# Linear attention: values projected and copied one turn later, and the square of the Newton step on ScalarE

## The edit

The values of a sequence are projected by TensorE one turn later, and copied by ScalarE one turn later. On VectorE the Newton step loses its first product: ScalarE squares the root behind the exponential into `w`, and VectorE multiplies that by the norm. The first projection of values also leaves the norm stage.

```diff
                     act.wait_ge(S["norm2"], 2 * b + 2)
                     a.activation(r, ss[:, 0, :], ACT.Ln, scale=2.0 ** 30).then_inc(S["r0"], 1)
-                    act.wait_ge(S["r0"], 2 * b + 1)
+                    act.wait_ge(S["r0"], 3 * b + 1)
                     a.activation(r, r, ACT.Exp, scale=-0.5).then_inc(S["r0"], 1)
+                    past(act, S["newton"], 2 * b)
+                    act.wait_ge(S["r0"], 3 * b + 2)
+                    a.activation(ss[:, 2, :], r, ACT.Square).then_inc(S["r0"], 1)
...
                         softplus(b - 1, 1 - p)
-                    if within(b, NB):
-                        values(b, p)
+                    if within(b - 1, NB):
+                        values(b - 1, 1 - p)
                     if within(b + 1, NB):
                         inv_norm(b + 1)
...
                     nw = S["newton"]
-                    dve.wait_ge(S["r0"], 2 * b + 2)
-                    v.tensor_tensor(w, norm2, r, ALU.mult).then_inc(nw, 1)
-                    dve.wait_ge(nw, 3 * b + 1)
-                    v.scalar_tensor_tensor(out=w, in0=w, scalar=-(2.0 ** 29), in1=r, op0=ALU.mult,
+                    dve.wait_ge(S["r0"], 3 * b + 3)
+                    v.scalar_tensor_tensor(out=w, in0=w, scalar=-(2.0 ** 29), in1=norm2, op0=ALU.mult,
                                            op1=ALU.mult).then_inc(nw, 1)
...
                     pe.wait_ge(S["lg"], NU - 1)
-                    values_of(0)
                     pe.wait_ge(S["onehot"], 2)
...
                         state(b - 2, p)
-                    if within(b + 1, NB):
-                        values_of(b + 1)
+                    if within(b, NB):
+                        values_of(b)
```

More of the change, by code:

```diff
@@ L1041, in norms @@
                     dve.wait_ge(S["sq"], b + 1)
-                    past(dve, S["r0"], 2 * b)
+                    past(dve, S["r0"], 3 * b)
                     v.tensor_reduce(norm2.rearrange("p (k h) -> p k h", k=K),
@@ L1049, in normalise @@
                     nw = S["newton"]
-                    dve.wait_ge(S["r0"], 2 * b + 2)
-                    v.tensor_tensor(w, norm2, r, ALU.mult).then_inc(nw, 1)
-                    dve.wait_ge(nw, 3 * b + 1)
-                    v.scalar_tensor_tensor(out=w, in0=w, scalar=-(2.0 ** 29), in1=r, op0=ALU.mult,
+                    dve.wait_ge(S["r0"], 3 * b + 3)
+                    v.scalar_tensor_tensor(out=w, in0=w, scalar=-(2.0 ** 29), in1=norm2, op0=ALU.mult,
                                            op1=ALU.mult).then_inc(nw, 1)
-                    dve.wait_ge(nw, 3 * b + 2)
+                    dve.wait_ge(nw, 2 * b + 1)
                     v.scalar_tensor_tensor(out=r, in0=w, scalar=1.5, in1=r, op0=ALU.add, op1=ALU.mult).then_inc(nw, 1)
-                    dve.wait_ge(nw, 3 * b + 3)
+                    dve.wait_ge(nw, 2 * b + 2)
                     past(dve, S["sp"], b - 1)
```

## The program it belongs to

```python
def _L1_attn_ref(x, W_qkv):
    ...
    b, n, dim = x.shape
    h = NUM_HEADS
    d = dim // h
    scale = d ** (-0.5)
    qkv = x @ W_qkv.T
    q, k, v = jnp.split(qkv, 3, axis=-1)
    ...
    q = jax.nn.softplus(_l2_normalize(q))
    k = jax.nn.softplus(_l2_normalize(k))
    kv = jnp.einsum('bhnd,bhnc->bhdc', k, v) * scale
    ksum = jnp.sum(k, axis=2) + EPS
    norm = 1.0 / jnp.einsum('bhnd,bhd->bhn', q, ksum)
    out = jnp.einsum('bhnd,bhdc,bhn->bhnc', q, kv, norm)
    return out.transpose(0, 2, 1, 3).reshape(b, n, dim)
```

## Baseline

| What | Value |
|---|---|
| Median of three runs | 671.04 us (670.39 to 673.04) |
| The profiled execution, its time | 670.88 us |
| The profiled execution, its span | 669.1 us |
| TensorE busy | 504.4 us (75%) |
| VectorE busy | 514.8 us (77%) |
| ScalarE busy | 481.5 us (72%) |
| Newton step's first product, L1051 on VectorE (128x128) | x16, mean 289 ns |
| Exponential of the roots, L615 on ScalarE (128x128) | x16, mean 310 ns |
| Copy of the values, L635 on ScalarE (128x512) | x16, mean 601 ns |

### Profiler output for the unedited kernel

One profiled execution on the slowest core, in us unless ns is written; L12 is line 12 of the kernel. 1 busy time (PEld: TensorE's weight loads), 2 busy tenths in 40 slices (PEclk: granted clock), 3 DMA queues, 4 the chain that ended last, 5 costly groups with the idle time before them and its releaser, 6 DMA issues.

```text
span 669.1 us, 18726 instructions
## 1 busy us (share of the span) xinstructions
PE 504.4 (75%) x5747; PEld 430.7 (64%) x5748; DVE 514.8 (77%) x1134; ACT 481.5 (72%) x1020; POOL 335.9 (50%) x353
## 2 busy tenths in 40 slices
PE   1267999999998999999202474898977999999900
PEld 0255777777777888888101463788876888889800
DVE  4988879899975767677299969889883776767738
ACT  2886888888887767677358875777773776767647
POOL 3600007777733767677400323777770476767720
PEclk9977999999999999999655567999999999999955
DMA  7999000343322434333350370333222244434257
GB/s 258 328 250 242 8 2 25 99 113 111 103 57 46 94 81 91 73 81 74 115 199 1 41 87 18 98 100 94 83 84 47 49 85 82 88 77 88 54 208 296
DMA packets 109950, 69.14 MB, mean 103 GB/s; under 512 B 79194, under 2 KB 93600, under 8 KB 109888
## 3 DMA queue, kind: packets, MB, share of 16 engines
q1 hardware_dynamic: 90048, 47.28, 27.5%
q0 software_dynamic: 19840, 21.07, 13.5%
HBM read 30.93 MB, written 33.18 MB: 96 GB/s over the span
## 4 chain that ended last, share of the span: by engine, by line
PE 49%; DVE 19%; ACT 14%; issue 9%; POOL 4%; DMA 2%; SPq 1%; ACTq 1%; POOLq 0%; DVEq 0%
PE bank L1193 13%; PE bank L1194 13%; PE bank L1195 12%; POOL experts_y L449 4%; PE bank L1310 3%; ACT tv L514 3%; ACT slots L523 3%; PE bank L1375 3%; ACT pt L671 2%; DVE stats L783 2%; PE bank L1361 2%; DVE h L1130 1%; DVE w L1166 1%; DVE x_sb L1173 1%; ACT h L679 1%
## 5 line engine op out<-in xcount | busy, mean ns | idle before, releaser
L449 POOL DMA_INDIRECT experts_y<-prob,ids x156 | 170.8, 1095 | 104.7 <-DVE prob L1136 57.9
L671 ACT ACTIVATE pt<-bank,b 128x256 f32<-128x256 f32 x312 | 122.6, 474 | 61.6 <-PE bank L1195 40.0
L438 POOL DMA_INDIRECT sorted_rows<-xn,pos x128 | 127.3, 995 | 39.4 <-issue 38.4
L1193 PE MATMUL bank<-w,h 128*128 x624 | 121.2, 218 | 6.3 <-DVE h L1130 4.6
L1194 PE MATMUL bank<-w,h 128*128 x624 | 118.6, 218 | 0.1
L1195 PE MATMUL bank<-w,h 128*128 x624 | 118.6, 218 | 0.0
L1193 PE MATMUL bank<-xgt,w 128*128 128x256 f16 x312 | 86.0, 276 | 5.4 <-DVE h L1128 2.9
L1194 PE MATMUL bank<-xgt,w 128*128 128x256 f16 x312 | 85.8, 275 | 0.0
L1195 PE MATMUL bank<-xgt,w 128*128 128x256 f16 x312 | 85.8, 275 | 0.0
L1126 DVE CAST h<-pt 128x512 f16<-128x512 f32 x78 | 35.4, 454 | 50.4 <-ACT pt L671 50.3
L1193 PEld LDWEIGHTS bank<-w,h 128*128 128x128 f16 x624 | 60.3, 97 | 16.5 <-issue 13.3
(11 more groups left out here) (200 smaller groups left out, 1492.1 us busy)
## 6 DMA issues: line engine op xcount, KB each, us to landing
sorted_rows<-slots SPq DMA_DIRECT2D x2, 5031.0 KB, 36.6
w<-experts_y SPq DMA_DIRECT2D x16, 512.0 KB, 7.6
x_sb<-in_L_attn_x SPq DMA_DIRECT2D x8, 512.0 KB, 6.0
h<-in_L_ffn_w SPq DMA_DIRECT2D x16, 256.0 KB
h<-in_L_ffn_W SPq DMA_DIRECT2D x16, 256.0 KB, 3.0
out<-x_sb SPq DMA_DIRECT2D x16, 256.0 KB, 2.9
experts_y<-prob,ids POOLq DMA_INDIRECT x156
w<-in_L_ffn_w POOLq DMA_DIRECT2D x16, 128.0 KB, 27.3
```

The source lines that it names most:

```text
L438: g.indirect_dma_start(rows_d[l][:, :], bass.IndirectOffsetOnAxis(pos[:, t:t + 1], 0), xn16[:, t, :], None).then_inc(L[l][f"scat{t % 4}"], 16)
L449: g.indirect_dma_start(y_d[l][:, :], bass.IndirectOffsetOnAxis(ids[:, r, t:t + 1], 0), y_sb[:, s % 4, t, :], None, bounds_check=NT * P - 1 ...
L671: a.activation(h32[:, g, c * TS:c * TS + TS], bank[:, 2 + 2 * (r % 2) + g, c * TS:c * TS + TS], ACT.Gelu if l == 0 else ACT.Relu, bias=b1[ ...
L1193: pe.matmul(out, left(0), right(0), start=start, stop=False)
```

## On the chip

The edit saved 0.95% of the run time.

The changed kernel takes 666.49 us (median of 6 runs, 663.72 to 667.39); the kernel before takes 672.04 us beside it (6 runs, 670.39 to 673.82). The ratio is 0.9905, with a 95% interval of 0.9888 to 0.9923. Run once more on another occasion, it took 665.89 us against 673.33 us, a ratio of 0.9881 (0.9866 to 0.9895). The forecast was 666.0 us.

What follows compares the result with a forecast made beforehand. A ring, ScalarE's value copy waiting for the kv product, was taken to bound linear attention. TensorE's waits of 4.3 and 1.2 us, 5.5 us, less 0.5 us for a new wait, led to 666.0 us, range 663.0 to 669.5 us.

Steps and rivals of the forecast that it cites:

- The turn would fall from 6.06 us to about 5.6 us: Linear attention's steady turns: opening the wait on the kv product shortens each turn from 6.06 us to about 5.6 us.
- TensorE's waits for the value copy would go whole: TensorE in linear attention: its 4.3 us of waits for the value copy, 13 waits, should vanish entirely.
- that sum: TensorE's waits: 4.3 us on values and 1.2 us on q's copy, 5.5 us, less 0.5 us for a new wait.
- The Square would fit into ScalarE's freed 1.5 us: ScalarE in each turn: the added Square, about 0.3 us, fits into the 1.5 us wait that goes.
- The way to the other side: Square delays q's copy, readout and inversion by 0.3 us or more in 16 turns, to 673 us; chance of slower 0.05.
- VectorE had spare time: VectorE in linear attention: it loses an operation of 289 ns and already had 8.3 us of waits for the readout.
- TensorE would become the limit: Linear attention's turn: without its two waits, TensorE's own work sets the pace, at about 5.6 us a turn.
- the ring through ScalarE: Value copy waits on ScalarE for the kv product, 21.1 us in 14 waits; roots and q's copy stand behind it.
- Nothing behind would swallow the gain: Behind linear attention: last scatter starts at 499.1 us, last result comes at 514.17 us, so ending 5 us earlier still passes.

## Review

### Why the prediction was right, and which step of it was not

The main cause of the gain is the value copy's wait for the kv product. Before, ScalarE stood at the value copy for 21.1 us in 14 waits within the stage, and the roots, q's copy, the readout and so the next kv product came behind it. With the values projected and copied one turn later that wait is gone, and that half of the change alone gave 667.97 us against 673.33 us, a ratio of 0.9924 (0.9901 to 0.9947). The whole change gave 0.9881 (0.9866 to 0.9895) beside it. In the traces that half shortens the stage by 3.11 of the 5.67 us.

**The turn would fall from 6.06 us to about 5.6 us: right.** Eight turns in the middle of the stage take 48.46 us before (6.06 each) and 45.01 us after (5.63 each). Eleven turns became 5.01 us shorter, where 5.0 us had been forecast.

**TensorE's waits for the value copy would go whole: right.** They were 4.3 us and have no row any more. The rest of that sum was off: of TensorE's waits for q's copy 0.9 us went (4.6 to 3.7 us), where 1.2 us less 0.5 us for the Square had been counted, and a wait of 1.4 us for VectorE's result came, which was not in the sum. These rows give 3.8 us and not 5.0 us.

**The Square would fit into ScalarE's freed 1.5 us: right, but only with the other half of the change.** With the Square alone, and the values where they were, the kernel took 676.52 us against 673.33 us. There the roots stood behind the value copy and its wait, and the Square between them and q's copy lengthened the turn by 0.30 us. In the whole change the roots start when VectorE has the norms, and ScalarE still idles 15.4 us there, 7.2 us of them in the middle of the stage. The way to the other side that was named, a Square that delays q's copy and the readout in every turn, is thus a real mechanism, and its price of about 0.3 us a turn was right, though 16 such turns are 4.8 us, which would take back nearly the whole gain, and not 2 us more than it, as was said. Beside the later value copy the exchange of the two operations gains on balance, as is told below.

**VectorE had spare time, and TensorE would become the limit: wrong.** This is the step that failed. The spare time had been read as 8.3 us of waits for the readout, but only 3.4 us of these lay in the middle of the stage, 433 to 488 us; the rest was in the start and the last turns. Once the ring through ScalarE is open, VectorE sets the pace where it had been taken to have time to spare. Eight turns in the middle, in us: length, busy time (count) of TensorE, its weight loads, VectorE, ScalarE and GpSimd, granted clock, DMA share, GB/s; first with the values later alone, then the whole change, then the whole change without the floor of the norms.

```profile
436.92:482.74 45.82, 43.40 (x416) 40.20 (x416) 43.65 (x88) 36.97 (x57) 34.84 (x37) 1.00 0.32 97
...
436.75:481.76 45.01, 42.37 (x417) 39.89 (x416) 41.08 (x81) 38.70 (x65) 34.64 (x35) 1.00 0.32 97
...
435.56:478.81 43.25, 42.18 (x418) 39.81 (x417) 39.26 (x73) 39.38 (x65) 33.33 (x33) 1.00 0.34 99
```

With the values alone VectorE is busy for 43.65 of 45.82 us, and it waits for nothing there. The Trainium skill, on its page "Perfetto Trace Analysis", section Engine Utilization, says that at least one engine of a well-tuned kernel should come near full use. The trace agrees here for a stretch, 95% for VectorE, though no engine exceeds 76% of the whole span after the change. In the changed kernel the turn is set by rings that go through VectorE's reduction and floor: in some turns readout, inversion, reduction, floor, masking, result and next readout, most of it on VectorE, in others from the floor through the roots and q's copy to the readout. Leaving out the floor, 0.235 us on VectorE, brought the turn from 5.63 to 5.41 us, with TensorE's work unchanged. TensorE was not far off as a limit: it is busy for 42.37 of 45.01 us in the changed kernel. The forecast of the turn held because these rings happen to be about as long as the turn that had been reckoned from TensorE's waits, which is luck.

**Half of the change was worth more than was said.** The operation taken from VectorE was counted as harmless, not as a gain. Behind the opened ring it brought the turn from 5.77 to 5.65 us and the first turns from 23.91 to 22.59 us, 2.57 us of the stage in all (111.08 to 108.51 us). The two halves do not add up: the Square alone costs 3.2 us by the medians, part of it by a fall of TensorE's clock in the last turns, and on top of the later values it gains 2.1 us.

**Nothing behind would swallow the gain: right, with less room than the forecast saw.** The scatters on GpSimd, by line: duration ns min/median/max, first and last start us, in the changed kernel:

```profile
L438 POOL DMA_INDIRECT sorted_rows<-xn,pos x128: 963/969/1438, 109.2 to 502.7; - x128
```

The last scatter starts at 502.7 us, 3.6 us later than before, while the stage ends earlier. Of these, 1.9 us are there at the first scatter of this layer (419.39 against 417.47 us); what makes the rest was not tried. In the kernel without the floor the experts waited for these rows, and the first loads landed 5.9 us after the last scatter's start (501.84 to 507.75 us). By that the rows of the changed kernel are there at about 508.6 us, an estimate, and the experts' first matmul starts at 511.01 us. A gain of some 2 us more is, by this estimate, all that can pass to the experts.

**Two terms were left out, and they partly cancel.** The first turns became 1.86 us shorter and the last four 1.21 us longer; both are told below. The stage's 5.67 us are near the forecast of 5.0 us, and so are the first medians, 5.55 us apart (672.04 to 666.49 us). On the second occasion they were 7.44 us apart (673.33 to 665.89 us), which is more than the traces explain.

### What to carry to other kernels

Before a copy is moved, follow what stands behind it in its own engine's order: here the two operations of the roots, q's copy and another engine's readout were queued behind it. Moving a small operation from one engine to another paid here only once the engine that lost it had come into the ring that sets the turn, and that depended on the other half of the same edit, so the halves should be timed alone. Read an engine's spare time from the stretch of the steady turns, not from the whole stage.

### What the runs showed of the hardware that was not expected

**VectorE is slowed beside GpSimd.** VectorE and GpSimd in the first turn, start us and length us, of the kernel before:

```profile
410.74 0.28 DVE L1051 TENSOR_TENSOR ss<-ss 128x128 f32<-128x128 f32 x1
411.06 1.03 DVE L1053 SCALAR_TENSOR_TENSOR ss<-ss 128x128 f32<-128x128 f32 x1
412.13 1.56 DVE L1056 SCALAR_TENSOR_TENSOR ss<-ss 128x128 f32<-128x128 f32 x1
...
410.91 1.04 POOL L414 TENSOR_TENSOR xgt<-xgt,small 128x512 f32<-128x512 f32 x1 [22.50 <-DVE small L973]
412.02 1.51 POOL L416 TENSOR_TENSOR xgt<-xgt 128x512 f32<-128x512 f32 x1
```

and of the changed kernel:

```profile
412.27 0.28 DVE L1054 SCALAR_TENSOR_TENSOR ss<-ss 128x128 f32<-128x128 f32 x1
412.59 1.03 DVE L1057 SCALAR_TENSOR_TENSOR ss<-ss 128x128 f32<-128x128 f32 x1
413.66 1.22 DVE L1060 TENSOR_TENSOR tv<-bank,ss 128x1024 f32<-128x1024 f32 x1
...
412.44 1.04 POOL L414 TENSOR_TENSOR xgt<-xgt,small 128x512 f32<-128x512 f32 x1 [22.88 <-DVE small L976]
413.56 1.52 POOL L416 TENSOR_TENSOR xgt<-xgt 128x512 f32<-128x512 f32 x1
```

An operation of 0.29 us takes 1.03 or 1.56 us when it starts while a GpSimd product runs, and ends 0.14 to 0.16 us behind it; the one that starts ahead of the product takes its 0.28 us. With one operation less, only one of VectorE's is caught: from the first to the last of the Newton step it was 2.95 us (410.74 to 413.69 us), and is 1.35 us (412.27 to 413.62 us). By the reduction behind it (414.86 us before, 414.80 us after), counted from the first reduction, the changed kernel is 1.26 us ahead, most of the 1.86 us of the first turns. With the Square alone the step is as short, and the first turns are 0.93 us shorter than before. The Trainium skill, on its page "GPSIMD Engine Reference", section Key points, says that GpSimd shares its SBUF interfaces with VectorE and that VectorE's instructions with two SBUF inputs contend with it. The trace agrees: the slowed operations read two tensors in SBUF, and the normalisation L1060 beside L416, which reads one of its two from PSUM, takes its usual 1.22 us.

**TensorE's clock falls in the last turns.** Two of the last four turns by windows between VectorE's inversions, in us: length, busy time (count) of TensorE, its weight loads, VectorE, ScalarE and GpSimd, granted clock, DMA share, GB/s. The kernel before:

```profile
492.92:498.54 5.62, 4.34 (x40) 3.90 (x40) 5.41 (x11) 4.47 (x7) 4.40 (x5) 1.00 0.15 49
498.54:503.63 5.09, 3.50 (x28) 3.22 (x28) 2.08 (x6) 3.08 (x4) 1.64 (x2) 1.00 0.10 29
```

the changed one:

```profile
487.25:492.79 5.54, 4.17 (x40) 3.94 (x40) 5.13 (x11) 4.81 (x9) 4.32 (x5) 1.00 0.15 49
492.79:499.16 6.37, 5.63 (x40) 5.50 (x40) 2.07 (x5) 3.33 (x5) 4.85 (x6) 0.73 0.15 49
```

and the second of these turns without the floor of the norms:

```profile
489.41:494.39 4.98, 4.17 (x40) 3.94 (x40) 2.08 (x6) 3.09 (x5) 3.76 (x5) 1.00 0.14 44
```

In one turn of the changed kernel, behind the last projections of q and k, the mean granted clock is 0.73, between its two levels of 1.2 and 2.4 GHz; from 494 to 497 us it is 0.50, the lower one. The same turn with the same 40 matmuls, without the floor, keeps 1.00: TensorE is busy for 4.17 us there instead of 5.63 us, and the turn takes 4.98 us instead of 6.37 us. The 12 matmuls more than before in it, the last values, are therefore not what makes it long. The last four turns are 1.21 us longer than before, where the clock stayed at 1.00. In the turn ahead of it TensorE was busy for 4.17 of 5.54 us in the changed kernel, and for 4.34 of 5.62 us before, where no fall followed. The fall was in the same turn with the values alone, in the last turn of the kernel without the floor, and in the last two turns with the Square alone, so it is not tied to the later values. What decides the turn in which it falls was not tried.
